# A linear-attention phase of a decoder kernel: 8x8 states in VectorE replaced by masked 128x128 score matrices

## The edit

The states are replaced by score matrices. ScalarE writes transposed keys, and four copies of transposed keys and queries in which only every fourth head is left (8 small activations a slot). TensorE multiplies groups of 32 rows (4 heads) of the keys with them, which gives all 16 heads' 128x128 scores of one row in four PSUM banks. VectorE multiplies these by the causal mask into SBUF (`masked_keys`, `masked`, four times a slot). TensorE applies the masked scores to the gradients, which VectorE writes into zeroed buffers so that each head fills its own 8 of 32 columns, and transposes the result back after ScalarE has copied it. Projections of q and k by rows go; the pipeline is four slots deep; the fillers go everywhere. VectorE's order puts other work between any two masks.

```diff
...
-        outer1, outer2 = sb("outer1", [P, 2, P * HD]), sb("outer2", [P, 2, P * HD])
...
+        kT, kqTm = sb("kT", [P, 2, W]), sb("kqTm", [P, 2, 2, 2, SUB, P])
+        proj = sb("proj", [P, PER, 3, 2, P])
+        keys, queries = sb("keys", [P, 2, H, P]), sb("queries", [P, 2, 2, H, P])
...
+        dz1, dz2 = sb("dz1", [P, 2, 8, H, HD]), sb("dz2", [P, 8, H, HD])
+        sT1, sT2 = sb("sT1", [P, W]), sb("sT2", [P, W])
...
+        p_s, p_x, p_y, p_z, p_w = ps("p_s", [P, 4, 512]), ps("p_x", [P, 512]), ps("p_y", [P, 512]), ps("p_z", [P, 512]), ps("p_w", [P, 512])
+        vg, z, qw = ([proj[:, u, c].rearrange("p r t -> p (r t)") for u in range(PER)] for c in range(3))
...
+        def apart(t):
+            return t.rearrange("p (a m e) -> p a m e", m=SUB, e=HD)
+
+        def own(t):
+
+            return t[:, :, ::SUB + 1]
+
+        def spread(t):
+            return t.rearrange("p (a m) -> p a m", m=SUB).unsqueeze(3).broadcast_to((P, 8, SUB, HD))
+
+        causal = upper[:].unsqueeze(1).broadcast_to((P, H, P))
+        scores = p_s[:].rearrange("p j (m t) -> p (j m) t", m=SUB)
...
+                def masked(b, u, r):
+                    dve.wait_ge(s.scores2_psum, b * 2 + (r + 1))
+                    dve.tensor_tensor(queries[:, u % 2, r], scores, causal, ALU.mult).then_inc(s.queries_ready, 1)
+
+                def masked_keys(b, r):
+                    dve.wait_ge(s.scores1_psum, b * 2 + (r + 1))
+                    dve.tensor_tensor(keys[:, r], scores, causal, ALU.mult).then_inc(s.keys_ready, 1)
+
+                for item in skewed(dve, 4, PAIRS):
                     chain.restart()
...
+                    for b, u in item(4):
                         dve.wait_ge(s.gnstd_ready, b + 1)
                         chain(dve.reciprocal(st3[:, 1], st3[:, 1]))
                         dve.tensor_tensor(heads(qw[u]), heads(qw[u]), wide(st3[:, 1]), ALU.mult).then_inc(s.ctx_ready, 1)
                     for b, u in item(2):
...
+                        dve.wait_ge(s.step1_psum, b + 1)
+                        dve.tensor_tensor(z2[:], z[u], p_z[:, 0:W], ALU.subtract).then_inc(s.z2_ready, 1)
+                    for b, u in item(1):
+                        masked_keys(b, 1)
+                    for b, u in item(3):
+                        dve.wait_ge(s.step2_psum, b + 1)
+                        chain(dve.tensor_tensor(qw[u], qw[u], p_w[:, 0:W], ALU.subtract))
                         dve.tensor_reduce(gs[:, 0], heads(qw[u]), AX.X, ALU.add).then_inc(s.sums_ready, 1)
...
+                    for b, u in item(2):
+                        dve.wait_ge(s.sq2_ready, b + 1)
+                        dve.tensor_reduce(st2[:, 0], heads(t2[:]), AX.X, ALU.add).then_inc(s.var2_ready, 1)
+                    for b, u in item(3):
                         dve.wait_ge(s.mean_psum, b + 1)
...
+                        chain(dve.tensor_scalar(st3[:, 0], p_w[:, W:W + 2 * H], 1.0 / (HD * S), None, ALU.mult))
                         dve.tensor_tensor(heads(qw[u]), heads(qw[u]), wide(st3[:, 0]), ALU.subtract).then_inc(s.centred_ready, 1)
+                    for b, u in item(1):
+                        dve.wait_ge(s.std1_ready, b + 1)
+                        gradient(z[u], vg[u], n1[:], d1[:], t1[:], st1)
+                        dve.tensor_tensor(own(dz1[:, u % 2]), apart(d1[:]), spread(st1[:, 1]), ALU.mult).then_inc(s.dz1_ready, 1)
                     for b, u in item(3):
+                        dve.wait_ge(s.sq3_ready, b + 1)
+                        dve.tensor_reduce(gs[:, 1], heads(t3[:]), AX.X, ALU.add).then_inc(s.squares_ready, 1)
+                    for b, u in item(1):
+                        masked(b, u, 0)
+                    for b, u in item(4):
                         dve.wait_ge(s.xb_ready, b + 1)
                         dve.wait_ge(s.out_psum, b + 1)
...
+                        dve.tensor_tensor(pair(R.x, b), side(xb[:]), side(p_x[:, 0:W]), ALU.add).then_inc(s.out_taken, 1)
                         dve.wait_ge(s.out_taken, b + 1)
                         chain(dve.tensor_copy(means[:, 0:1], eps[:]))
                         chain(pair_stats(R, dve, b, chain))
...
+                    for b, u in item(3):
+                        dve.wait_ge(s.sqmean_psum, b + 1)
+                        dve.tensor_scalar(st3[:, 0], p_w[:, W + 2 * H:W + 4 * H], 1.0 / (HD * S), EPS, ALU.mult, ALU.add).then_inc(s.gnvar_ready, 1)
+                    for b, u in item(1):
+                        masked(b, u, 1)
+                    for b, u in item(2):
                         dve.wait_ge(s.std2_ready, b + 1)
                         gradient(z2[:], vg[u], n2[:], d2[:], t2[:], st2)
                         chain(dve.tensor_tensor(heads(d2[:]), heads(d2[:]), wide(st2[:, 1]), ALU.mult))
...
+                        dve.wait_ge(s.dz1_ready, b + 1)
+                        dve.tensor_tensor(own(dz2[:]), apart(d2[:]), own(dz1[:, u % 2]), ALU.add).then_inc(s.dz2_ready, 1)
+                    for b, u in item(0):
+                        masked_keys(b, 0)
+                        dve.wait_ge(s.sq1_ready, b + 1)
+                        dve.tensor_reduce(st1[:, 0], heads(sq1[:]), AX.X, ALU.add).then_inc(s.var1_ready, 1)
...
+                    for b, u in item(0):
+                        act.wait_ge(s.kq_psum, b + 1)
+                        act.activation(kT[:, u % 2], p_y[:, 0:W], ACT.Identity, bias=bqk[:, 0:1])
+                        for c in range(2):
+                            for m in range(SUB):
+                                last = act.activation(kqTm[:, u % 2, c, :, m], side(p_y[:, c * W:(c + 1) * W]), ACT.Identity,
+                                                      scale=head4[:, m:m + 1], bias=bhead[:, c, m:m + 1])
+                        last.then_inc(s.kq_ready, 1)
...
             @block.tensor
             def _(pe):
...
+                def scored(u, r, c):
+                    for j in range(4):
+                        rows = slice(32 * j, 32 * j + 32)
+                        mm = pe.matmul(p_s[:, j], kT[rows, u % 2, r * P:(r + 1) * P], kqTm[rows, u % 2, c, r].rearrange("p m t -> p (m t)"), start=True, stop=True)
+                    return mm
+
+                def applied(out, a, dz):
+                    for r in range(2):
+                        for m in range(SUB):
+                            for j in range(4):
+                                mm = pe.matmul(out[32 * j:32 * j + 32, r * P:(r + 1) * P], dz[:, 4 * r + j, SUB * m:SUB * (m + 1)].rearrange("p n e -> p (n e)"),
+                                               a[:, r, SUB * j + m], start=(m == 0), stop=(m == SUB - 1))
+                    return mm
+
+                def rows_of(out, sT):
+                    for r in range(2):
+                        mm = pe.transpose(out[:, r * P:(r + 1) * P], sT[:, r * P:(r + 1) * P], R.ident[:])
+                    return mm
+
...
+                for item in skewed(pe, 4, PAIRS):
                     for b, u in item(0):
                         pe.wait_ge(s.xhat_ready, b + 1)
                         for r in range(2):
...
+                            mm = pe.transpose(p_x[:, r * P:(r + 1) * P], xhat[:, r * P:(r + 1) * P], R.ident[:])
                         mm.then_inc(s.xT_psum, 1)
...
+                    for b, u in item(0):
+                        pe.wait_ge(s.xT_ready, b + 1)
+                        after(pe, s.proj_read, b * 2)
+                        pe.matmul(p_y[:, 0:W], wproj[:, P:W], xT[:], start=True, stop=True)
+                        pe.matmul(p_y[:, W:2 * W], wproj[:, 0:P], xT[:], start=True, stop=True).then_inc(s.kq_psum, 1)
+                    for b, u in item(4):
                         pe.wait_ge(s.ctx_ready, b + 1)
                         for r in range(2):
...
+                            mm = pe.transpose(p_x[:, W + r * P:W + (r + 1) * P], qw[u][:, r * P:(r + 1) * P], R.ident[:])
                         mm.then_inc(s.ctxT_psum, 1)
...
+                    for b, u in item(3):
+                        pe.wait_ge(s.sums_ready, b + 1)
+                        pe.matmul(p_w[:, W:W + 2 * H], R.ones[:], gs[:, 0], start=True, stop=True).then_inc(s.mean_psum, 1)
+                    for b, u in item(1):
+                        pe.wait_ge(s.keys_ready, b * 2 + 2)
+                        scored(u, 0, 1).then_inc(s.scores2_psum, 1)
+                    for b, u in item(4):
+                        pe.wait_ge(s.ctxT_ready, b + 1)
                         for r in range(2):
...
+                            mm = pe.matmul(p_x[:, r * P:(r + 1) * P], cT[:, r * P:(r + 1) * P], wout[:], start=True, stop=True)
+                        mm.then_inc(s.out_psum, 1)
+                    for b, u in item(0):
+                        pe.wait_ge(s.kq_ready, b + 1)
+                        for r in range(2):
+                            if r == 1:
+                                pe.wait_ge(s.proj_read, b * 2 + 1)
```

(119 more changed lines are left out.)

110 lines of the change are left out of this document (23 added, 87 removed).

## The computation

```python
def _L1_attn_ref(x, Wproj, bproj, W0, ln_g, ln_b, gn_g, gn_b, Wout, bout):
    q, k, v = split_heads(x @ Wproj + bproj)
    ln_f = lambda z: _ln(z, ln_g, ln_b)
    mask = jnp.tril(jnp.ones((s_, s_)))
    Z = jnp.einsum('bhsd,de->bhse', k, W0)
    y1, vjp1 = jax.vjp(ln_f, Z)
    dz1 = vjp1(y1 - v)[0]
    KK = mask * jnp.einsum('bhtd,bhsd->bhts', k, k)
    Z2 = Z - jnp.einsum('bhts,bhsd->bhtd', KK, dz1)
    y2, vjp2 = jax.vjp(ln_f, Z2)
    dz2 = vjp2(y2 - v)[0]
    A = mask * jnp.einsum('bhtd,bhsd->bhts', q, k)
    ctx = jnp.einsum('bhsd,de->bhse', q, W0) - jnp.einsum('bhts,bhsd->bhtd', A, dz1 + dz2)
    # normalise ctx over (tokens, features) of each head, scale and shift
    return ctx @ Wout + bout
```

## Baseline

| what | value |
|---|---|
| median of 3 runs | 4256.7 us (4251.28 to 4260.63) |
| the profiled execution's own time | 4255.34 us |
| its span in the trace | 4253.5 us |
| mean granted TensorE clock | 0.848 |
| busy, of the whole span: PE, DVE, ACT, POOL | 77%, 65%, 43%, 17% |
| the phase's state sums on TensorE, first and last start | 862.6 and 1328.0 us |

### One profiled run, no edit

How to read it: one execution, slowest core, us unless ns; L and a number is a source line. 1 busy time by engine, 2 the same in 40 slices (tenths; PEclk the granted TensorE clock), 3 DMA queues, 4 the chain that set the end, 5 groups by cost and what they waited for, 6 DMA issues and landing times. The chain is left out here.

```text
span 4253.5 us, 71152 instructions
## 1 busy us (share of the span) xinstructions
PE 3267.3 (77%) x22808; PEld 2400.0 (56%) x22809; DVE 2784.9 (65%) x8181; ACT 1811.6 (43%) x5219; POOL 732.6 (17%) x947
## 2 busy tenths in 40 slices
PE   2668469467664888587778867999799997886897
PEld 2545259422222665475556654666577776665786
DVE  6546643489996777247885544555477775557997
ACT  1346334111111665234775433222155553445886
POOL 0045533200001677443000210000100000000000
PEclk9889579778886666588886777999899998998999
DMA  4040057300003100334000012333200000000000
GB/s 120 1 171 0 28 170 234 120 0 0 0 0 109 53 0 1 91 124 109 0 0 0 1 39 63 101 100 100 73 1 0 0 0 4 0 0 16 1 0 20
DMA packets 135738, 197.08 MB, mean 46 GB/s; under 512 B 24858, under 2 KB 90840, under 8 KB 133846
## 3 DMA queue, kind: packets, MB, share of 16 engines
q1 hardware_dynamic: 124078, 186.31, 14.0%
q0 software_dynamic: 11520, 9.05, 0.7%
HBM read 151.49 MB, written 58.63 MB: 49 GB/s over the span
## 5 line engine op out<-in xcount | busy, mean ns | idle before, releaser
L95 POOL TENSOR_TENSOR rstd<-vareps,minus_half 128x32 f32<-128x32 f32 x10 | 54.4, 5442 | 1179.7 <-DVE vareps L86 1155.9
L2622 ACT ACTIVATE l_ffn_sg<-l_ffn_p_g 128x512 f32<-128x512 f32 x168 | 100.4, 598 | 355.0 <-PE l_ffn_p_g L2659 355.0
L2593 DVE TENSOR_TENSOR l_ffn_part<-l_ffn_sg,l_ffn_share 128x512 f32<-128x512 f32 x168 | 116.3, 692 | 190.5 <-ACT l_ffn_sg L2622 189.1
L1278 PE MATMUL l_attn_p_s<-l_attn_outer,l_attn_upper 128*128 128x512 f32 x256 | 166.9, 813 | 75.5 <-DVE l_attn_outer L1221 58.8
L2649 PEld LDWEIGHTS l_ffn_p_o<-l_ffn_wd,l_ffn_h 128*128 128x128 f32 x1344 | 175.7, 191 | 85.0 <-issue 76.0
L1442 POOL DMA_INDIRECT slots_in<-l_xattn_x,l_xattn_slot x192 | 190.3, 991 | 81.9 <-issue 49.8
L2769 ACT ACTIVATE l_attn_E<-l_attn_p_s,l_attn_nm 128x128 f32<-128x128 f32 x512 | 181.3, 386 | 2.9 <-DVE l_attn_nm L2727 2.9
L2649 PE MATMUL l_ffn_p_o<-l_ffn_wd,l_ffn_h 128*128 128x128 f32 x1344 | 178.0, 275 | 2.3 <-DVE l_ffn_h L2596 1.6
L2659 PE MATMUL l_ffn_p_g<-l_ffn_f_xTall,l_ffn_wg 128*128 (+1 forms) x336 | 173.6, 599 | 0.5 <-DVE l_ffn_turned L2584 0.5
L2661 PE MATMUL l_ffn_p_u<-l_ffn_f_xTall,l_ffn_wu 128*128 (+1 forms) x336 | 172.5, 595 | 0.0
L1278 PEld LDWEIGHTS l_attn_p_s<-l_attn_outer,l_attn_upper 128*128 128x128 f32 x256 | 64.0, 262 | 164.8 <-issue 131.1
(11 more groups left out here) (813 smaller groups left out, 9503.3 us busy)
## 6 DMA issues: line engine op xcount, KB each, us to landing
l_experts_w<-in_L_ffn_w SPq DMA_DIRECT2D x72, 512.0 KB
l_ffn_share<-share_rows SPq DMA_DIRECT2D x112, 256.0 KB, 3.1
slots_in<-l_xattn_empty SPq DMA_DIRECT2D x8, 2145.0 KB, 24.1
shares_out<-l_xattn_zero SPq DMA_DIRECT2D x24, 512.0 KB, 10.5
l_out_got<-shares_out SPq DMA_DIRECT2D x16, 768.0 KB, 4.5
l_attn_toep<-kernel_rows SPq DMA_DIRECT2D x1, 8192.0 KB, 31.3
xattn_toep<-ssm_rows SPq DMA_DIRECT2D x1, 8192.0 KB, 31.7
l_slots_w<-in_L_ffn_w SPq DMA_DIRECT2D x32, 176.0 KB
```

The costliest lines, as they stand in the source:

```text
L1278: mm = pe.matmul(p_s[:, r, a], upper[:], outer[:, r, a * 512:(a + 1) * 512], start=True, stop=True)
L2593: dve.tensor_tensor(part[:, w], sg[:, w], share[:, slot], ALU.mult).then_inc(s.share_used, 1)
L2622: act.activation(sg[:, k], p_g[:, k], ACT.Silu).then_inc(s.silu_ready, 1)
```

## A guess before measuring

VectorE was taken as the limit of the second self-attention's steady stretch, busy 113.22 of 120 us. 82 us saved, less 32 for waits and 8 for setup and a deeper pipeline, gave 42 us and 4214 us, range 4180 to 4256.

## On the chip

About level: a run takes 0.33% less time than it did.

| | before | after |
|---|---|---|
| median of 10 runs | 4259.0 us | 4242.9 us |
| ratio, 95% interval | | 0.9967 [0.9957, 0.9977] |
| span of the profiled execution | 4253.5 us | 4246.4 us |
| VectorE busy in it | 2784.9 us | 2704.9 us |
| the phase, from its `rstd` to that of the next phase | 523.7 us | 509.0 us |

The kernel became faster by 0.33%, about 14 us; 42 us were forecast. VectorE lost 80 us of work, and the phase became 14.7 us shorter.

What follows compares the result with a forecast made beforehand.

Steps and rivals of the forecast that it cites:

- VectorE loses 5.1 us a slot, 82 us in all: Second self-attention: VectorE sheds 14.3 us of products and reductions per slot, gains four masks of 9.2 us; 16 pairs.
- this time lies all on the path: Second self-attention: all of VectorE's lost 5.1 us a slot shortens the kernel, 82 us over 16 pairs.
- scores and applications cost TensorE 4 to 5 us a slot: TensorE's new work per slot, at about 0.6 us a score group and 34 ns per 32x128 output.
- the fillers' going lowers the clock: Without fillers TensorE idles more and a lower granted clock is expected; no separate size given.
- 2 us a slot come back as waits: VectorE's masks wait for matmuls on one shared PSUM buffer; 2 us a slot, 32 us given back.
- The two masks that it named as the tightest: Second query mask, behind first application and second group-norm sum; second key mask, behind second application; no separate size.
- 8 us go to set-up and one more stage: 8 us given back in all for a pipeline one slot deeper and more setup.
- The way to the other side: TensorE stays at its lower clock, VectorE waits 6 us a slot instead of 2: about 4281 us; chance of slower 0.12.

## Looking back

### Why the prediction missed: the limit moved from VectorE to a chain through three engines at the lower clock

The forecast was 42 us saved and 4214 us. Measured were about 14 us (0.33%) and 4242.9 us: the right way and inside the range given, but a third of the gain.

The main cause: the change took 5.1 us of VectorE's work out of every slot (one pair of rows), but the slot shrank only from 29.71 to 27.27 us, since it became a closed chain of dependent steps through ScalarE, TensorE and VectorE. TensorE's long links in it, the two applications of the masked scores to the gradients, ran mostly at the lower clock level (3.34 and 3.64 us, against 1.96 us at the upper one). The same chain, with still less to hide it, made the filling of the pipeline longer. So the step that failed is that the whole of VectorE's saving lies on the path, for all 16 pairs, less 2 us of waits a slot and 8 us in all for set-up and a deeper pipeline. Of the 27 us by which the forecast was off, 8 lie in the 12 steady slots and 19 in set-up and filling, where 14.5 us were lost and the forecast's sum has a gain of 4 us.

With fillers (matmuls whose result nobody reads) put back into the new kernel both applications took 1.96 us in seven of 12 steady slots, which were 24.17 us long, and the launch took 4207.8 us, 0.9859 [0.9842, 0.9875] of the kernel before; as changed it is 0.9967 [0.9957, 0.9977]. So by the two ratios about 1.1% of the time, some 46 us, hangs on the fillers that the change left out, and by the length of the phase in the traces 35.9 us. In the kernel before, leaving its own fillers out cost only 0.24% [0.15, 0.34], about 10 us.

Point by point:

- **That VectorE loses 5.1 us a slot, 82 us in all: right.** Its busy time in the trace fell by 80.0 us. Per slot it was busy 28.0 of 29.7 us before (the forecast's 29.3 us for the slot was a count over a window) and 22.9 of 27.3 after. Masks of 2048 elements took 2.29 us each, where 2.3 was worked out.
- **That this time lies all on the path: wrong.** It did until VectorE was no longer the limit. After the change the slot is the chain of 27.27 us in which one instruction releases the next without slack: second application, ScalarE's copy of it, the next normalisation and its transposes, ScalarE's eight copies, two projections, first application, group-norm sum, query scores, mask, second gradient. ScalarE is in it though it is busy a third of the time (81 of 240 us): four copies more that nobody reads made the slot 3.4 us longer, and four copies fewer made it 1.7 us shorter. VectorE's waits named only TensorE, and the wait that looked like the one to remove, 1.6 us ahead of the second key mask, was not the limit: with that mask's scores moved forward, between the halves of the second application, the wait halved and the slot grew from 27.27 to 30.74 us.
- **That scores and applications cost TensorE 4 to 5 us a slot: wrong, they cost 11.9 us.** Four score groups took 1.14, 1.14, 1.14 and 1.48 us and two applications 3.34 and 3.64 us. Two errors lie in it. The profile counts an f32 matmul as two instructions (four score matmuls stand as x8, the 32 of an application as x64), so a price per counted instruction was half that of a matmul: a score group is 1.14 us, not 0.6, at the upper level. And the price came from a phase at that level (granted clock 0.99), while the second application ran wholly and the first mostly at the lower one.
- **That the fillers' going lowers the clock: right, but priced far too low.** The granted clock of the steady stretch fell from 0.86 to 0.82 only, but that is a mean: the time at the lower level lies on the links of the chain, and 3.1 us of a slot hang on it. The second application starts after 3.91 us of idle, runs at a granted clock of 0.50 and takes 3.64 us; after fillers in that place it runs at 1.00 and takes 1.96 us. The Trainium skill says in "TensorE: Matmul & The Clock Gate" (What's actually happening) that "the default state is throttled, and activity releases the throttle"; the trace agrees.
- **That 2 us a slot come back as waits: measured 2.7 us** (5.14 us of work less, 2.44 us of slot less). Over 12 steady slots this is 8 us of the 27 us by which the forecast was off. The two masks that it named as the tightest do wait, the second query mask 0.84 us and the second key mask 1.60 us in a steady slot.
- **That 8 us go to set-up and one more stage, with the saving counted over all 16 pairs: this is the larger part of the miss.** The first pair's first sum, the one that ends VectorE's slot, comes 9.2 us later (two fills of zeros of 1.76 and 0.91 us; then 16.2 us instead of 9.5 from the first transposes to that sum, with nine activations and a mask in between), the next three slots are 5.8 us longer, the drain 0.5 us shorter. Together this lost 14.5 us where the forecast's sum has a gain of 4 us (four pairs at 3.1 us each, less 8). With few pairs under way little hides the chain, and the granted clock there was 0.50 to 0.68. The runs bear this out: with four of ScalarE's copies fewer the first sum came 1.8 us earlier and the three slots took 9.9 us less, with four more it came 1.7 us later and they took 4.9 us more, and the fillers took 9.2 us off the three slots. The two fills of zeros were not taken out alone, so their share is read from the timeline only.
- **The way to the other side, waits of 6 us a slot at the lower clock for good and 4281 us** (4279 us with the forecast's own 5.1 us a slot), did not come: VectorE idled 4.4 us of a slot, 2.7 more than before, since TensorE was at the lower level for only part of a slot, 0.50 in the second application and 1.00 in the query scores.

### What to carry to other kernels

When an engine that bounds a loop loses a sixth of its work, look for the next limit as a ring: follow one instruction forward from releaser to released until it meets itself one slot later, through engines that are mostly idle, and add up the links. Fillers on TensorE were worth 0.24% here while VectorE covered its matmuls, and 1.1% once these matmuls stood in such a ring, so a change that moves the limit onto TensorE's latency should be timed with them and without. Prices per matmul are to be taken from the wall time of a whole burst in the timeline, and savings per slot only for the slots in which the pipeline is full.

### What the runs showed of the hardware that was not expected

- The 32 column-tiled f32 matmuls of one application (128 rows, 32 columns each, 128 streamed) took 1.96 us at the upper level of the clock (granted 1.00) and 3.64 us at the lower one (0.50), a ratio of 1.86; a group of four 32-row score matmuls of 512 columns took 1.14 and 2.09 us, a ratio of 1.83.
- Fillers in one idle place of the slot did not raise the mean granted clock (0.82 with 20 of them ahead of the second application, as without any); the lower level came back at the next links. Fillers in three places raised it to 0.94 over the steady stretch, and to 1.00 in the three slots from 962 to 1034.5 us.
